# A graph network kernel on one core: order of the first loads, edge tiles woven into the node projection, broadcast one-hots

## The chip, the cores and the metric

The kernel runs on 1 core of one Trainium2 chip. The metric is the device time of one execution in microseconds (us). The kernel before takes 163.65 us, the median of 3 runs (163.24 to 164.01).

## The reference, cut to what matters

128 nodes with 768 features, 2048 edges with 256 features, then two layers. The change touches only the start of the first one (all in float32):

```
h = relu(layernorm(x))
nodes = h @ Wn.T + bn                      # node projection
edge_proj = edge_features @ We.T + be
for l in range(3):
    msgs = nodes[src] + nodes[dst] + edge_proj
    agg = segment_sum(msgs, dst, num_segments=128)
    h = relu(layernorm(concat([nodes, agg]) @ W1[l].T + b1[l]) * g[l] + b[l])
    nodes = h @ W2[l].T + b2[l] + nodes
# then attention over the 128 nodes, a residual, and a graph attention layer
```

## The kernel before, in words

**Float32 by splitting.** A weight tile is split into a high part (rounded to the fast float32 form) and the low rest; activations likewise. A product is three passes of TensorE: high by high, high by low, low by high. The weights arrive as a stream of 26 groups of 1152 KB. Each group is two jobs of 3 x 128 rows by 384 columns. For each job ScalarE makes `w_hi` (`high`, L746), VectorE makes `w_lo` (`low`, L970), and TensorE runs three groups of 3 matmuls (L346, L349, L355). The stream goes through a ring of 8 groups; SyncE (SP) issues its loads in order (L262), and `w_hi` and `w_lo` hold 4 jobs.

**Edges by one-hot products.** Nothing is gathered. The segment sum over `dst` is a product with a one-hot matrix: 16 tiles of 128 edges, `ef_sumT = sum over tiles of ef_tile.T @ onehot(dst)_tile`. Line 393 of `edge_features` does this on TensorE in float32, two matmuls a tile, each of which shows as two instructions in the trace. The count matrix `onehot(src).T @ onehot(dst)` in bfloat16 (L488) replaces `nodes[src]`. VectorE makes the one-hots: 16 `tensor_scalar` compares against an iota row for `dst` (L903, float32) and 16 for `src` (L934, bfloat16). ScalarE casts the float32 one to bfloat16 (L754). Edge features are loaded in four parts of 4 tiles (512 KB each; I call them ef0 to ef3).

**Every engine has a stream written out by hand.** The parts that matter, up to about 30 us:

- SP issues idx, ef0, x, ef1, ef2, weight group 0, ef3, weight group 1; then it waits for `bias_split` and issues nine small loads `brow<-bias_p` (L279), then `we` (L282) and the weight groups from 2 on. ScalarE's own queue issues `bias_sb` (L697) and `small` (L698, 161 KB) at the start.
- TensorE runs 42 filler matmuls on `ones` (`keep_warm`, L366), then ef0 and ef1, `xhat_turn(0)` (L376, six transposes of the normalised x), ef2, the counts (L488), ef3, and then `nodes_product(0, 0)`. That is, in order: `passes_hi(0,0)`, `passes_hi(1,0)`, `turn_counts` (L437 to L440), `nodes_shift(0)` (bias, L336), `passes_lo(0,0)`, `passes_lo(1,0)`, `passes_hi(0,1)`, `passes_lo(0,1)`, `edges_product` (L451 and L452, 24 matmuls), `passes_hi(1,1)`, `nodes_turn` (L382), `passes_lo(1,1)`. The numbers in brackets are the half of the output and the half of the contraction; job 0 is (0,0), job 1 (1,0), job 2 (0,1), job 3 (1,1).
- VectorE: the index cast, `dst` one-hots, the bias split (L909 to L912), statistics of x (L915), `xhat` (L925), `src` one-hots, `countT` out of PSUM (L981), `low(0)`, `low(1)`, `hT_low`, `low(2)`, `hT_low`, then `degree`, `mask` and `vlr` (L988 to L995) from what `turn_counts` left, `low(3)`, and so on.
- ScalarE: `std`, the cast of the `dst` one-hots, the ReLUs that follow the transposes (L710, L712), `high(0)`, `high(1)`, a copy of the edge sums (L760), `high(2)` and on.

From `nodes_product` to the end the streams repeat: three layers of 12 jobs each, attention, and the second layer of the network. Nothing of that is touched.

Of the kernel before, what the change touches and what calls it, by code (L numbers as in the profile page):

```python
# [5 lines left out]
ALU = mybir.AluOpType  # L6
# [11 lines left out]
L = 3  # L18
C = D // 128
HC = C // 2  # L20
# [7 lines left out]
NG = NH1 // ZG  # L28
Z_BANKS, T_BANKS = (6, 7, 0), (4, 5, 6)
EPS = 1e-5  # L30
WARM, REST = 42, 24
SCALE = DH0 ** -0.5
SLOPE = 0.2
MASKED = -1e30
# [22 lines left out]
def build(nc, x, idx, ef, wstream, we, wo, biases, small_in, out):  # L57
    ctx = ExitStack()
    with ctx:
# [3 lines left out]
        def sem(name):  # L63
            return ctx.enter_context(nc.semaphore(name))
# [130 lines left out]
            sem, ["in_x", "in_idx", "in_we", "in_wo", "in_small", "in_bias"])  # L195
        in_brow = [sem(f"in_brow{i}") for i in range(3)]
        in_ef = [sem(f"in_ef{i}") for i in range(4)]
        in_slot = [sem(f"in_slot{i}") for i in range(SLOTS)]
        hi_ready, lo_ready, job_used = sem("hi_ready"), sem("lo_ready"), sem("job_used")
        pool_step = sem("pool_step")  # L200
# [56 lines left out]
        @block.sync  # L257
        def _(sp):
            def load(g):
                if g >= SLOTS:  # L260
                    sp.wait_ge(lo_ready, 2 * (g - SLOTS) + 2)
                sp.dma_start(ring[:, g % SLOTS, :, :], wstream[g]).then_inc(in_slot[g % SLOTS], 16)  # L262

            sp.dma_start(idx_sb[:], idx).then_inc(in_idx, 16)
            for i in range(4):
                es = slice(EF_LOADS[i], EF_LOADS[i + 1])
                sp.dma_start(ef_sb[:, es, :], ef[:, es, :]).then_inc(in_ef[i], 16)
                if i == 0:
                    sp.dma_start(x_sb[:], x).then_inc(in_x, 16)
                if i == 2:  # L270
                    load(0)
            for g in range(1, G_N):
                load(g)
            sp.wait_ge(bias_split, 1)
            r = 0
            for i, rows in enumerate(((L + 1) * C, (L + 1) * C, L * C)):

                for p in range(3):
                    sp.dma_start(brow[32 * i + p:32 * i + p + 1, 0:rows * 128].rearrange("o (r n) -> o r n", n=128),  # L279
                                 bias_p[r:r + rows, p, :]).then_inc(in_brow[i], 16)  # L280
                r += rows
            sp.dma_start(we_sb[:], we).then_inc(in_we, 16)  # L282
            for g in range(G_N, GROUPS):
                load(g)
            for i in range(wo_slots):
                sp.wait_ge(lo_ready, 2 * (GROUPS - SLOTS + i) + 2)
            sp.dma_start(wo_sb[:], wo).then_inc(in_wo, 16)
            for g in (1, 0, 2):
                sp.wait_ge(y0_ready if g == 0 else y_ready, max(g, 1))
                cs = slice(g * ZG * DH1, (g + 1) * ZG * DH1)  # L290
                sp.dma_start(out[:, cs], y[:, cs]).then_inc(stored, 16)
            sp.wait_ge(stored, 16 * NG)


        @block.gpsimd
        def _(pool):
            nc.gpsimd.iota(iota[:], [[1, 128]], base=0, channel_multiplier=0,
                           allow_small_or_imprecise_dtypes=True).then_inc(consts, 1)
            nc.gpsimd.memset(ones[:], 1.0).then_inc(ones_ready, 1)  # L299
            nc.gpsimd.memset(ones_f[:], 1.0).then_inc(ones_ready, 1)  # L300
            nc.gpsimd.memset(eps[:], EPS).then_inc(consts, 1)
            nc.gpsimd.memset(ident[:], 0.0).then_inc(pool_step, 1)
            pool.wait_ge(pool_step, 1)
            nc.gpsimd.affine_select(out=ident[:], in_=ident[:], compare_op=ALU.not_equal, fill=1.0, base=0,
                                    pattern=[[-1, 128]], channel_multiplier=1).then_inc(consts, 1)
            nc.gpsimd.memset(wbd[:], 0.0).then_inc(wbd_zero, 1)
            nc.gpsimd.memset(vlr[:], 0.0).then_inc(wbd_zero, 1)
            pool.wait_ge(consts, 3)
            nc.gpsimd.tensor_copy(identb[:], ident[:]).then_inc(identb_ready, 1)
            nc.gpsimd.memset(a_parts[:], 0.0).then_inc(a_parts_zero, 1)  # L310
            nc.gpsimd.memset(sel[:], 0.0).then_inc(sel_ready, 1)
            for part in range(3):
                pool.wait_ge(sel_ready, 1 + part)
                nc.gpsimd.affine_select(out=sel[:], in_=sel[:], compare_op=ALU.not_equal, fill=1.0, base=-32 * part,
                                        pattern=[[-1, 2 * NH1]], channel_multiplier=1).then_inc(sel_ready, 1)

            pool.wait_ge(lo_ready, JOBS)
            nc.gpsimd.memset(ft[:, :, DH1:DH1 + 1], 1.0).then_inc(ft_ones, 1)

            pool.wait_ge(scaled, 1)  # L320
            pool.wait_ge(x1_ready, 2)
            cs = slice(0, ZG * DH1)
            nc.gpsimd.tensor_tensor(y[:, cs], y[:, cs], res[:, 0:ZG, :].rearrange("p h o -> p (h o)"),
                                    ALU.add).then_inc(scaled, 1)
            pool.wait_ge(scaled, 2)
            nc.gpsimd.tensor_scalar(y[:, cs], y[:, cs], 0.0, None, ALU.max).then_inc(scaled, 1)
            pool.wait_ge(scaled, 3)
            nc.gpsimd.tensor_tensor(y[:, cs], y[:, cs], x1[:, cs], ALU.add).then_inc(y0_ready, 1)
# [3 lines left out]
        def _(pe):  # L332
# [72 lines left out]
            def nodes_product(ver, j0):  # L405

                def passes_hi(half, part):
                    products_hi(banks[2 + half], j0 + 2 * part + half,
                                [hT_hi[:, part * HC + i, :] for i in range(HC)],
                                hT_hi_ready, C * ver + part * HC, start=ver == 0 and part == 0)  # L410

                def passes_lo(half, part):
                    products_lo(banks[2 + half], j0 + 2 * part + half,
                                [hT_lo[:, part * HC + i, :] for i in range(HC)], (hT_lo_ready, 2 * ver + part + 1),
                                stop=part == 1)

                passes_hi(0, 0)
                passes_hi(1, 0)
                if ver == 0:
                    turn_counts()  # L420
                    nodes_shift(0)
                passes_lo(0, 0)
                passes_lo(1, 0)
                passes_hi(0, 1)
                passes_lo(0, 1)
                if ver == 0:
                    edges_product()
                passes_hi(1, 1)
                nodes_turn(ver, 0)
                passes_lo(1, 1)  # L430
# [48 lines left out]
                         (agg_lo_ready, 2 * l + part + 1), stop=part == 1)  # L479

            edge_features(range(0, ET // 2))
            pe.wait_ge(consts, 3)
            xhat_turn(0)
            edge_features(range(ET // 2, ET - 4))

            pe.wait_ge(onehot_b, 2)
            for j in range(ET):
                mm = pe.matmul(banks[6][:, 0:128], oh_srcb[:, j, :], oh_dstb[:, j, :], start=j == 0, stop=j == ET - 1)  # L488
            mm.then_inc(count_psum, 1)
            edge_features(range(ET - 4, ET)).then_inc(ef_psum, 1)  # L490
            nodes_product(0, 0)

            for l in range(L):
# [201 lines left out]
        @block.scalar  # L695
        def _(act):
            act.dma_start(bias_sb[:], biases).then_inc(in_bias, 16)  # L697
            act.dma_start(small[:], small_in).then_inc(in_small, 16)  # L698

            def std_of(n):  # L700
                act.wait_ge(stats_ready, n + 1)
# [48 lines left out]

            nc.scalar.activation(spare[:], eps[:], ACT.Sqrt)
            act.wait_ge(onehot_f, 4)
            std_of(0)
            nc.scalar.copy(oh_dstb[:], oh_dst[:]).then_inc(onehot_b, 1)  # L754
            turned_relus(0)
            high(0)
            high(1)
            act.wait_ge(ef_psum, 1)
            for k in range(2):
                ins = nc.scalar.copy(ef_sumT[:, k, :], banks[k][:, 0:128])  # L760
            ins.then_inc(ef_ready, 1)
            high(2)
            high(3)
            high(J_N)
            nodesT_high(0, 0)
# [122 lines left out]
        def _(dve):  # L888
# [10 lines left out]
            dve.wait_ge(in_idx, 16)  # L899
            dve.wait_ge(consts, 3)  # L900
            link(V.tensor_copy(idxf[:], idx_sb[:]))
            for j in range(ET):
                ins = V.tensor_scalar(oh_dst[:, j, :], iota[:], idxf[:, 1, j:j + 1], None, ALU.is_equal)  # L903
                if j + 1 in EF_LOADS:
                    ins.then_inc(onehot_f, 1)


            dve.wait_ge(in_bias, 16)
            link(V.tensor_copy(bias_p[:, 0, :], bias_sb[:]))  # L909
            link(V.tensor_tensor(bias_r[:, 0, :], bias_sb[:], bias_p[:, 0, :], ALU.subtract))  # L910
            link(V.tensor_copy(bias_p[:, 1, :], bias_r[:, 0, :]))
            V.tensor_tensor(bias_p[:, 2, :], bias_r[:, 0, :], bias_p[:, 1, :], ALU.subtract).then_inc(bias_split, 1)  # L912

            def stats_half(half, src):
                return V.bn_stats(stats[:, half, :], src)  # L915
# [14 lines left out]
            link(stats_half(1, x_sb[:, HF:D]))  # L930
            aggregate_stats()
            normalise(0, [x_sb[:, 0:HF], x_sb[:, HF:D]])
            for j in range(ET):
                ins = V.tensor_scalar(oh_srcb[:, j, :], iota[:], idxf[:, 0, j:j + 1], None, ALU.is_equal)  # L934
            ins.then_inc(onehot_b, 1)

            def nodes_out(ver, half):
                hs = slice(half * HF, (half + 1) * HF)
# [290 lines left out]
```

## Time and profile before

| | us |
|---|---|
| median of 3 runs | 163.65 (163.24 to 164.01) |
| the profiled execution | 163.95 |
| its span in the trace | 162.1 |
| TensorE busy | 151.5 (93%) |
| VectorE busy | 134.7 (83%) |
| ScalarE busy | 109.4 (67%) |
| GpSimd busy | 5.1 (3%) |

The span is what the trace covers; 1.85 us of the profiled execution's time lie around it. Rows are given in us from the start of the span. In the names of engines PE is TensorE's matmuls, PEld its weight loads, DVE VectorE, ACT ScalarE, POOL GpSimd, and SPq and ACTq are the queues from which SyncE and ScalarE issue transfers.

### The profile page before, as it was taken

The page shows a single profiled execution, that of the slowest core. Times are in us where ns is not written, and L with a number is a line of the kernel's source. Part 1 is how long each engine was busy: PE and PEld are TensorE (multiplying, and loading weights), DVE is VectorE, ACT ScalarE, POOL GpSimd, SP SyncE. Part 2 cuts the span into 40 slices and gives each one's busy share as a digit, 9 for nine tenths or more (in the row PEclk, how much of TensorE's full clock was granted, in tenths as well). Part 3 has the DMA queues.
Part 4 walks back from the last instruction along what each step waited for, and adds up shares of the span by engine and source line. Part 5 has one row for each costly group of instructions (what it writes and reads, how often), then busy time and mean ns, then how long its engine had stood idle before and what let it go on. Part 6 is the DMA issues. An engine that isn't in the chain of part 4 may idle for free.

```text
span 162.1 us, 2705 instructions
## 1 busy us (share of the span) xinstructions
PE 151.5 (93%) x1017; PEld 137.1 (85%) x1017; DVE 134.7 (83%) x225; ACT 109.4 (67%) x183; POOL 5.1 (3%) x22
## 2 busy tenths in 40 slices
PE   6699999999989999989999989999999999979990
PEld 6689898999779899869899869898989969966780
DVE  3786797999889999779999888995968996473974
ACT  3059632897594898595797677687694887247870
POOL 6000000000000000000000000000000000000023
PEclk9999999999999999999999999999999999999997
DMA  4999999999999999948879850089800000000002
GB/s 94 334 420 401 325 416 430 427 425 418 427 414 430 420 412 339 391 193 291 291 291 302 354 221 0 0 190 200 198 0 0 2 0 4 0 0 4 0 0 97
DMA packets 5826, 37.13 MB, mean 229 GB/s; under 512 B 1044, under 2 KB 1622, under 8 KB 2390
## 3 DMA queue, kind: packets, MB, share of 16 engines
q1 hardware_dynamic: 5593, 36.77, 60.7%
q10 hardware_dynamic: 221, 0.20, 0.5%
q8 instruction: 8, 0.13, 0.3%
q14 instruction: 4, 0.03, 0.1%
HBM read 36.52 MB, written 0.39 MB: 228 GB/s over the span
## 4 chain that ended last, share of the span: by engine, by line
PE 77%; DVE 9%; DMA 7%; ACT 2%; SPq 2%; issue 1%; DVEq 0%
PE bank L346 18%; PE bank L355 17%; PE bank L349 17%; DMA shared<-ef 7%; DVE xhat L925 3%; PE bank L471 2%; PE bank L336 2%; PE bank L579 2%; PE bank L575 2%; PE bank L583 2%; PE bank L382 2%; DVE stats L915 1%; PE bank L376 1%; PE bank L393 1%; PE bank L681 1%
## 5 line engine op out<-in xcount | busy, mean ns | idle before, releaser
L970 DVE TENSOR_TENSOR w_lo<-ring,w_hi 128x1152 fp32r<-128x1152 f32 x52 | 68.9, 1351 | 3.1 <-ACT w_hi L746 2.9
L746 ACT CAST w_hi<-ring 128x1152 fp32r<-128x1152 f32 x52 | 58.7, 1158 | 8.0 <-PE bank L355 4.4
L346 PE MATMUL bank<-w_hi,aggT_hi 128*128 128x384 f32 x84 | 19.9, 344 | 0.0
L349 PE MATMUL bank<-w_lo,aggT_hi 128*128 128x384 f32 x84 | 19.3, 337 | 0.0
L355 PE MATMUL bank<-w_hi,aggT_lo 128*128 128x384 f32 x84 | 18.9, 340 | 0.0
L346 PE MATMUL bank<-w_hi,nodesT_hi 128*128 128x384 f32 x72 | 17.8, 355 | 0.0
L349 PE MATMUL bank<-w_lo,nodesT_hi 128*128 128x384 f32 x72 | 16.4, 335 | 0.0
L355 PE MATMUL bank<-w_hi,nodesT_lo 128*128 128x384 f32 x72 | 16.4, 335 | 0.0
L346 PEld LDWEIGHTS bank<-w_hi,aggT_hi 128*128 128x128 f32 x84 | 14.7, 188 | 0.6 <-ACT aggT_hi L712 0.5
L349 PEld LDWEIGHTS bank<-w_lo,aggT_hi 128*128 128x128 f32 x84 | 14.9, 188 | 0.2 <-DVE w_lo L970 0.2
L355 PEld LDWEIGHTS bank<-w_hi,aggT_lo 128*128 128x128 f32 x84 | 14.6, 188 | 0.3 <-issue 0.3
L346 PEld LDWEIGHTS bank<-w_hi,nodesT_hi 128*128 128x128 f32 x72 | 12.0, 188 | 2.0 <-ACT nodesT_hi L725 1.3
L349 PEld LDWEIGHTS bank<-w_lo,nodesT_hi 128*128 128x128 f32 x72 | 12.9, 188 | 0.0
L355 PEld LDWEIGHTS bank<-w_hi,nodesT_lo 128*128 128x128 f32 x72 | 12.8, 188 | 0.0
L366 PE MATMUL bank<-ones 128*128 128x128 bf16 x142 | 11.4, 247 | 1.3 <-POOL ones L299 1.3
L366 PEld LDWEIGHTS bank<-ones 128*128 128x128 bf16 x142 | 10.2, 113 | 2.5 <-POOL ones L299 1.2
L725 ACT CAST nodesT_hi<-bank 128x384 fp32r<-128x384 f32 x8 | 3.8, 480 | 11.5 <-PE bank L382 11.5
L702 ACT ACTIVATE std<-mv,eps 128x1 f32<-128x1 f32 x5 | 1.5, 294 | 14.1 <-DVE mv L918 14.1
L393 PE MATMUL bank<-shared 128*128 128x128 f32 x64 | 8.0, 278 | 1.8 <-DMA shared<-ef 1.8
L393 PEld LDWEIGHTS bank<-shared 128*128 128x128 f32 x64 | 7.4, 192 | 2.3 <-issue 2.3
L376 PE MATMUL bank<-ident,xhat 128*128 128x128 f32 x30 | 6.1, 295 | 2.9 <-DVE xhat L925 1.8
L1077 DVE TENSOR_TENSOR w_lo<-ring,w_hi 96x1536 fp32r<-96x1536 f32 x4 | 7.0, 1753 | 1.6 <-ACT w_hi L813 1.5
(150 smaller groups left out, 218.1 us busy)
## 6 DMA issues: line engine op xcount, KB each, us to landing
ring<-wstream SPq DMA_DIRECT2D x26, 1152.0 KB, 10.2
ring<-wo SPq DMA_DIRECT2D x1, 2304.0 KB, 13.2
shared<-ef SPq DMA_DIRECT2D x4, 512.0 KB, 7.8
we_sb<-we SPq DMA_DIRECT2D x1, 768.0 KB, 6.1
x_sb<-x SPq DMA_DIRECT2D x1, 384.0 KB, 6.5
out<-ring SPq DMA_DIRECT2D x3, 128.0 KB, 1.7
small<-small_in ACTq DMA_DIRECT2D x1, 161.0 KB, 5.9
brow<-bias_p SPq DMA_DIRECT2D x6, 6.0 KB
```

Of the source, the lines that this page charges most:

```text
L336: pe.matmul(bank[:, 0:HF], ones[p:p + 3, :], brow[p:p + 3, c + at:c + at + HF], start=start, stop=False)
L346: pe.matmul(bank[:, 0:HF], his[i], w_hi[:, js, i, :], start=start and i == 0, stop=False)
L349: pe.matmul(bank[:, 0:HF], his[i], w_lo[:, js, i, :], start=False, stop=False)
L355: mm = pe.matmul(bank[:, 0:HF], los[i], w_hi[:, j % JSLOTS, i, :], start=False, stop=stop and i == JU - 1)
L366: pe.matmul(banks[bank][:, 0:128], ones[:], ones[:], start=True, stop=True)
L376: mm = pe.transpose(turned(n, c)[1], xhat[:, c * 128:(c + 1) * 128], ident[:])
L393: mm = pe.matmul(banks[k][:, 0:128], ef_sb[:, j, k * 128:(k + 1) * 128], oh_dst[:, j, :], start=j == 0, stop=j == ET - 1)
L725: nc.scalar.copy(nodesT_hi[:, half * HC:(half + 1) * HC, :], bank3(4 + half, HC)).then_inc(nodesT_hi_ready, 1)
L746: nc.scalar.copy(w_hi[:, j % JSLOTS, :, :], ring[:, g % SLOTS, part * JU:(part + 1) * JU, :]).then_inc(hi_ready, 1)
L925: V.tensor_scalar(xhat[:, a * 128:b * 128], halves[half][:, at:at + (b - a) * 128], mv[:, 0:1], rstd[:, 0:1], ALU.subtract, ALU.mult).then ...
L970: V.tensor_tensor(w_lo[:, j % JSLOTS, :, :], ring[:, g % SLOTS, part * JU:(part + 1) * JU, :], w_hi[:, j % JSLOTS, :, :].bitcast(F32), ALU ...
L1077: V.tensor_tensor(wo_lo[:, k % 3, :, :], wo_chunk(k), wo_hi[:, k % 3, :, :].bitcast(F32), ALU.subtract).then_inc(wo_lo_ready, 1)
```

## The change

Seven edits, all at the start of the kernel:

- SP's order becomes idx, ef0, x, ef1, the first half of weight group 0 (with a semaphore of its own, `in_first`), its second half, ef2, ef3, weight group 1, `small`, `we`, and the groups from 2 on. SP no longer waits for anything before the ring is full, and `small` leaves ScalarE's queue.
- The bias split moves from VectorE to GpSimd, and GpSimd issues the nine `brow` loads, once weight group 0 has landed.
- VectorE makes the one-hots with 4 + 1 `tensor_tensor` compares of broadcast operands (128x512 four times for `dst`, 128x2048 once for `src`) in place of 32 `tensor_scalar` compares; the `src` one now comes ahead of the statistics of x.
- TensorE: ef0, ef1, counts, `xhat_turn(0)`, then `nodes_product` with ef2 after `passes_hi(0,0)` and ef3 after `passes_hi(1,0)`.
- `turn_counts` and `nodes_shift(0)` move from behind `passes_hi(1,0)` to behind `passes_hi(0,1)`.
- ScalarE: the cast of the one-hots comes ahead of `std`; `high(0)` comes ahead of the ReLUs and waits for the first half of group 0 alone; `high(1)` sits between the first three ReLUs and the other six; `high(2)` comes ahead of the copy of the edge sums.
- 30 filler matmuls at the start in place of 42.

```diff
-WARM, REST = 42, 24
+WARM, REST = 30, 24
@@ sync
             sp.dma_start(idx_sb[:], idx).then_inc(in_idx, 16)
-            for i in range(4):
-                es = slice(EF_LOADS[i], EF_LOADS[i + 1])
-                sp.dma_start(ef_sb[:, es, :], ef[:, es, :]).then_inc(in_ef[i], 16)
-                if i == 0:
-                    sp.dma_start(x_sb[:], x).then_inc(in_x, 16)
-                if i == 2:
-                    load(0)
-            for g in range(1, G_N):
-                load(g)
-            sp.wait_ge(bias_split, 1)
...
+            load_edges(0)
+            sp.dma_start(x_sb[:], x).then_inc(in_x, 16)
+            load_edges(1)
+            sp.dma_start(ring[:, 0, 0:JU, :], wstream[0][:, 0:JU, :]).then_inc(in_first, 16)
+            sp.dma_start(ring[:, 0, JU:GU, :], wstream[0][:, JU:GU, :]).then_inc(in_slot[0], 16)
+            load_edges(2)
+            load_edges(3)
+            load(1)
+            sp.dma_start(small[:], small_in).then_inc(in_small, 16)
             sp.dma_start(we_sb[:], we).then_inc(in_we, 16)
@@ gpsimd
+            pool.wait_ge(in_bias, 16)
+            nc.gpsimd.tensor_copy(bias_p[:, 0, :], bias_sb[:]).then_inc(bias_split, 1)
...
+            pool.wait_ge(bias_split, 4)
+            pool.wait_ge(in_slot[0], 16)
+            r = 0
+            for i, rows in enumerate(((L + 1) * C, (L + 1) * C, L * C)):
+
+                for p in range(3):
+                    pool.dma_start(brow[32 * i + p:32 * i + p + 1, 0:rows * 128].rearrange("o (r n) -> o r n", n=128),
+                                   bias_p[r:r + rows, p, :]).then_inc(in_brow[i], 16)
+                r += rows
@@ tensor, nodes_product
                 passes_hi(0, 0)
+                if ver == 0:
+                    edge_features(range(ET // 2, ET - 4))
                 passes_hi(1, 0)
+                if ver == 0:
+                    edge_features(range(ET - 4, ET)).then_inc(ef_psum, 1)
+                passes_lo(0, 0)
+                passes_lo(1, 0)
+                passes_hi(0, 1)
                 if ver == 0:
                     turn_counts()
                     nodes_shift(0)
-                passes_lo(0, 0)
-                passes_lo(1, 0)
-                passes_hi(0, 1)
                 passes_lo(0, 1)
@@ tensor
             edge_features(range(0, ET // 2))
-            pe.wait_ge(consts, 3)
-            xhat_turn(0)
-            edge_features(range(ET // 2, ET - 4))
-
             pe.wait_ge(onehot_b, 2)
             for j in range(ET):
                 mm = pe.matmul(banks[6][:, 0:128], oh_srcb[:, j, :], oh_dstb[:, j, :], start=j == 0, stop=j == ET - 1)
             mm.then_inc(count_psum, 1)
-            edge_features(range(ET - 4, ET)).then_inc(ef_psum, 1)
+            pe.wait_ge(consts, 3)
+            xhat_turn(0)
             nodes_product(0, 0)
@@ scalar
-            act.dma_start(small[:], small_in).then_inc(in_small, 16)
...
             act.wait_ge(onehot_f, 4)
+            nc.scalar.copy(oh_dstb[:], oh_dst[:]).then_inc(onehot_b, 1)
             std_of(0)
-            nc.scalar.copy(oh_dstb[:], oh_dst[:]).then_inc(onehot_b, 1)
-            turned_relus(0)
-            high(0)
+            act.wait_ge(in_first, 16)
+            nc.scalar.copy(w_hi[:, 0, :, :], ring[:, 0, 0:JU, :]).then_inc(hi_ready, 1)
+            turned_relu(0, 0, None, hT_hi, hT_hi_ready)
             high(1)
+            turned_relu(0, 0, None, hT, hT_ready)
+            turned_relu(0, 1, None, hT, hT_ready)
+            act.wait_ge(hT_ready, C)
+            nc.scalar.copy(hT_hi[:, HC:C, :], hT[:, HC:C, :]).then_inc(hT_hi_ready, HC)
+            high(2)
             act.wait_ge(ef_psum, 1)
...
-            high(2)
             high(3)
@@ vector
-            for j in range(ET):
-                ins = V.tensor_scalar(oh_dst[:, j, :], iota[:], idxf[:, 1, j:j + 1], None, ALU.is_equal)
...
+            def one_hot(dst, side, js):
+                n = js.stop - js.start
+                return V.tensor_tensor(dst[:, js, :], iota[:].unsqueeze(1).to_broadcast([128, n, 128]),
+                                       idxf[:, side, js].unsqueeze(2).to_broadcast([128, n, 128]), ALU.is_equal)
+
+            for i in range(4):
+                one_hot(oh_dst, 1, slice(EF_LOADS[i], EF_LOADS[i + 1])).then_inc(onehot_f, 1)
+            one_hot(oh_srcb, 0, slice(0, ET)).then_inc(onehot_b, 1)
```

## Rows read from the trace of the kernel before

**Rows 1.** The page, chain that ended last, shares of the span by engine.

```profile
PE 77%; DVE 9%; DMA 7%; ACT 2%; SPq 2%; issue 1%; DVEq 0%
```

**Rows 2.** Windows: stretch, busy us of PE, PEld, DVE, ACT, POOL, PEclk, DMA share, GB/s.

```profile
10.00:20.00 10.00, 9.83 (x86) 9.29 (x84) 7.50 (x24) 8.12 (x17) 0.00 (x0) 1.00 0.98 370
20.00:30.00 10.00, 10.00 (x66) 9.04 (x66) 8.77 (x22) 4.29 (x5) 0.00 (x0) 1.00 1.01 425
```

**Rows 3.** Timeline of TensorE, 0 to 17 us: start, length, instructions, idle before them.

```profile
1.25 4.66 PE L366 MATMUL bank<-ones 128*128 128x128 bf16 x42 [1.25 <-POOL ones L299]
...
7.27 2.02 PE L393 MATMUL bank<-shared 128*128 128x128 f32 x16 [1.35 <-DMA shared<-ef]
...
9.57 2.02 PE L393 MATMUL bank<-shared 128*128 128x128 f32 x16 [0.27 <-DMA shared<-ef]
...
11.43 0.82 PE L376 MATMUL bank<-ident,xhat 128*128 128x128 f32 x6
...
12.08 1.95 PE L393 MATMUL bank<-shared 128*128 128x128 f32 x16
...
13.87 1.06 PE L488 MATMUL bank<-shared 128*128 128x128 bf16 x16
...
15.09 2.02 PE L393 MATMUL bank<-shared 128*128 128x128 f32 x16 [0.17 <-DMA shared<-ef]
...
16.87 0.77 PE L346 MATMUL bank<-w_hi,aggT_hi 128*128 128x384 f32 x3
```

**Rows 4.** Timeline of TensorE, 17 to 29 us.

```profile
19.06 0.27 PE L437 MATMUL bank<-ident,countT 128*128 128x128 f32 x1
...
20.01 0.49 PE L336 MATMUL bank<-brow,ones 3*128 3x384 bf16 x2
...
23.15 0.38 PE L451 MATMUL bank<-ef_sumT,we_sb 128*128 128x128 f32 x2
...
25.74 0.77 PE L346 MATMUL bank<-w_hi,aggT_hi 128*128 128x384 f32 x3
...
28.24 0.79 PE L346 MATMUL bank<-w_hi,nodesT_hi 128*128 128x384 f32 x3
```

**Rows 5.** Timeline of VectorE, 2 to 23 us.

```profile
2.95 3.22 DVE L903 TENSOR_SCALAR shared<-iota,idxf 128x128 f32<-128x128 bf16 x16
...
8.18 1.16 DVE L915 BATCH_NORM_STATS2 stats<-x_sb 128x6 f32<-128x384 f32 x2 [0.97 <-DMA x_sb<-x]
...
14.96 0.29 DVE L981 COPY countT<-bank 128x128 f32<-128x128 f32 x1 [1.29 <-PE bank L488]
...
21.26 0.28 DVE L988 COPY degree<-bank 128x128 f32<-128x128 f32 x1
...
21.66 0.51 DVE L995 COPY vlr<-bank 64x6 f32<-64x6 f32 x4
```

**Rows 6.** Timeline of ScalarE, 9 to 24 us.

```profile
9.88 1.88 ACT L754 CAST shared<-shared 128x2048 bf16<-128x2048 f32 x1
...
11.95 0.61 ACT L710 ACTIVATE aggT_hi<-bank 128x128 fp32r<-128x128 f32 x3 [0.19 <-PE bank L376]
...
23.30 1.15 ACT L746 CAST w_hi<-ring 128x1152 fp32r<-128x1152 f32 x1 [2.75 <-DMA ring<-wstream]
```

**Rows 7.** Groups by form: count, then busy us in all and mean ns of one.

```profile
L970 DVE TENSOR_TENSOR w_lo<-ring,w_hi 128x1152 fp32r<-128x1152 f32 x52 | 68.9, 1351 | 3.1 <-ACT w_hi L746 2.9
...
L1067 DVE TENSOR_TENSOR shared<-shared,prec 128x512 f32<-128x512 f32 x2 | 1.4, 693 | 0.1
...
L309 POOL CAST identb<-ident 128x128 bf16<-128x128 f32 x1 | 0.3, 294 | 0.0
```

**Rows 8.** Timeline of the two issuing queues.

```profile
1.38 0.37 ACTq L698 DMA_DIRECT2D small<-small_in  x1
...
7.24 7.08 SPq L279 DMA_DIRECT2D brow<-bias_p  x9
```

**Rows 9.** Weight group 1 alone, issued at 4.56: us from issue to landing.

```profile
DMA to landing us min/median/max: 13.7/13.7/13.7
```

More of the change, by code:

```diff
@@ L197, in build @@
         in_ef = [sem(f"in_ef{i}") for i in range(4)]
+        in_first = sem("in_first")
         in_slot = [sem(f"in_slot{i}") for i in range(SLOTS)]
@@ L262, in load, with load_edges @@
                 sp.dma_start(ring[:, g % SLOTS, :, :], wstream[g]).then_inc(in_slot[g % SLOTS], 16)
-            sp.dma_start(idx_sb[:], idx).then_inc(in_idx, 16)
-            for i in range(4):
+            def load_edges(i):
                 es = slice(EF_LOADS[i], EF_LOADS[i + 1])
                 sp.dma_start(ef_sb[:, es, :], ef[:, es, :]).then_inc(in_ef[i], 16)
-                if i == 0:
-                    sp.dma_start(x_sb[:], x).then_inc(in_x, 16)
-                if i == 2:
-                    load(0)
-            for g in range(1, G_N):
-                load(g)
-            sp.wait_ge(bias_split, 1)
[L275 to L281, printed above, removed]
+            sp.dma_start(idx_sb[:], idx).then_inc(in_idx, 16)
+            load_edges(0)
[7 more added lines that the diff above has]
+            sp.dma_start(small[:], small_in).then_inc(in_small, 16)
             sp.dma_start(we_sb[:], we).then_inc(in_we, 16)
@@ L315, in _ @@
                                         pattern=[[-1, 2 * NH1]], channel_multiplier=1).then_inc(sel_ready, 1)
+            pool.wait_ge(in_bias, 16)
+            nc.gpsimd.tensor_copy(bias_p[:, 0, :], bias_sb[:]).then_inc(bias_split, 1)
+            pool.wait_ge(bias_split, 1)
+            nc.gpsimd.tensor_tensor(bias_r[:, 0, :], bias_sb[:], bias_p[:, 0, :], ALU.subtract).then_inc(bias_split, 1)
+            pool.wait_ge(bias_split, 2)
+            nc.gpsimd.tensor_copy(bias_p[:, 1, :], bias_r[:, 0, :]).then_inc(bias_split, 1)
+            pool.wait_ge(bias_split, 3)
+            nc.gpsimd.tensor_tensor(bias_p[:, 2, :], bias_r[:, 0, :], bias_p[:, 1, :], ALU.subtract).then_inc(bias_split, 1)
+            pool.wait_ge(bias_split, 4)
[6 more added lines that the diff above has]
+                r += rows
             pool.wait_ge(lo_ready, JOBS)
@@ L901, in _ @@
             link(V.tensor_copy(idxf[:], idx_sb[:]))
-            for j in range(ET):
-                ins = V.tensor_scalar(oh_dst[:, j, :], iota[:], idxf[:, 1, j:j + 1], None, ALU.is_equal)
[L904 to L912, printed above, removed]
+            def one_hot(dst, side, js):
[5 more added lines that the diff above has]
+            one_hot(oh_srcb, 0, slice(0, ET)).then_inc(onehot_b, 1)
             def stats_half(half, src):
@@ L932, in _ @@
             normalise(0, [x_sb[:, 0:HF], x_sb[:, HF:D]])
-            for j in range(ET):
-                ins = V.tensor_scalar(oh_srcb[:, j, :], iota[:], idxf[:, 0, j:j + 1], None, ALU.is_equal)
-            ins.then_inc(onehot_b, 1)
             def nodes_out(ver, half):
```

## The prediction

> **What bounds the kernel now.** I read the chain first: TensorE holds 77% of it [rows 1]. The windows show where: between 10 and 20 us it is busy 9.83 of 10 us, between 20 and 30 us all 10 [rows 2], and after that the streams are untouched by the change. So the change can move the end only by moving the moment at which TensorE has finished the start-up work. I take one anchor, the first matmul of `passes_hi(1,1)`, at 25.74 us [rows 4]: all work that the change reorders lies ahead of it, and behind it the order is the same. What the anchor moves by, the end moves by, if the next stage does not give it back.
>
> Then the timeline up to the anchor. TensorE's first real work begins at 7.27, released by the landing of ef0; it waits again 0.27 us for ef1 at 9.57 and 0.17 us for ef3 at 15.09 [rows 3]. The reader should see how little idle time there is: from 7.27 to 25.74 is 18.47 us, while the pieces add up to about 17.7 (four edge blocks of 1.86, each the distance 9.57 to 11.43; transposes 0.65; counts 0.89, 1.06 less the 0.17 by which such a block outlasts its successor's start; nine groups of three matmuls from 0.52, 4.8 with the 0.09 that the first one lost; `turn_counts` 0.95, the distance 19.06 to 20.01; biases 0.43; edge product 2.59, 23.15 to 25.74) [rows 3, 4]. The nine groups are `passes_hi(0,0)`, `(1,0)`, `(0,1)` at two each, and three of `passes_lo`. No order of this work can win more than the 0.75 us of gaps plus whatever ef0 lands earlier.
>
> **Part by part: loads.** In the first microseconds the 161 KB of `small` travel on ScalarE's queue beside ef0 and x [rows 8]. At the 425 GB/s of a full stretch [rows 2] that is 0.39 us; the change puts them behind group 1. I take ef0 at 6.8 instead of 7.2, x at 7.8 instead of 8.15, ef1 at 9.1 instead of 9.5. Bounds: 0 if the early loads are held by something else (x lands late on its own account, [rows 5]), 0.8 if the empty stretch also closes. Group 1 holds 1152 KB, 2.8 us at that rate, and lands at 4.56 + 13.7 = 18.3 [rows 9]; its data are preceded by the same loads as before but `small`, so I expect 17.9. The halves of group 0 I put at 10.5 and 11.9 (ef1 plus 1.4 each), ef2 at 13.2 and ef3 at 14.5 (1.3 for each 512 KB). SP's nine `brow` issues cost 7.08 us of its queue [rows 8], and `we` and group 2 are issued behind them; ScalarE waits 2.75 us for group 2 until 23.30 [rows 6]. That goes, but ScalarE's next work there feeds a job that TensorE starts at 28.24 [rows 4], 4 us later, so it is worth nothing at the anchor. Group 2 would land about 1 us sooner.
>
> **VectorE.** `dst` compares took 3.22 us for 16 [rows 5]. The nearest row for a broadcast compare is the broadcast multiply of 128x512 at 693 ns; the slope from it to 128x1152 at 1351 ns is 1.03 ns a column [rows 7]. So 4 x 0.69 = 2.8, and 0.69 + 1536 x 0.00103 = 2.3 us for `src`. They end at 2.95 + 2.8 + 2.3 = 8.05, x landing at 7.8. Statistics, `std` and `xhat` follow as before (the first `xhat` 2.8 us behind the statistics' start), so the transposes could begin near 10.9. They are not wanted before 11.85, so 0.9 us covers a compare that costs up to 11% of the whole more, or GpSimd disturbing VectorE.
>
> **GpSimd.** Four short operations replace VectorE's. Their nearest row is a 294 ns cast [rows 7]; even at 1 us each they end by 9, beside work. Nothing before shows a transfer issued from GpSimd; the nearest are SP's nine, 0.79 us each [rows 8]. The first three, all that `nodes_shift(0)` needs, would be issued by 11.9 + 2.4 = 14.3 and land by 17, for a use at 22.1. Bounds: nothing gained, and a loss only if one issue takes over 3 us. The Trainium skill, "DMA: Bandwidth & Descriptors", in its section on queues, rings and completion order, says that each DMA engine takes turns between the queues that have work for it. By it `brow` passes SP's backlog, and the sum stays as it is; if instead it had to wait for all that SP has queued by then, `nodes_shift(0)` would wait too, which is part of D below.
>
> **TensorE, step by step.** ef0 at 6.8 ends at 8.7; TensorE waits for ef1 until 9.1 (0.4 lost). ef1 ends at 10.96, the counts at 11.85. ScalarE's cast (1.88 us [rows 6]) has been done since about 7.7. Now two branches. Transposes from 11.85; the first ReLU follows them by 0.52 (11.43 to 11.95 [rows 3, 6]) and takes 0.2, so `passes_hi(0,0)` starts at 12.62 and its high pass ends near 13.2. VectorE copies `countT` 1.09 behind the counts' start (13.87 to 14.96 [rows 3, 5]), at 12.05; then `low(0)` runs 12.36 to 13.71. **TensorE waits for it until 13.75**: 0.12 + 0.55 of new idle time, which before was covered by the counts and ef3. Then low weights to 14.28, ef2 to 16.14, `passes_hi(1,0)` to 17.19 (`high(1)` 12.9 to 14.1, `low(1)` to 15.5: covered), ef3 to 19.05, two `passes_lo` to 20.1. `passes_hi(0,1)` needs `high(2)` by 20.1 and `low(2)` by 20.6; with group 1 at 17.9 they end at 19.1 and 20.45: just in time. It ends at 21.14, `turn_counts` at 22.09, the biases at 22.52, `passes_lo(0,1)` at 23.04. VectorE's `degree` to `vlr` take 0.91 (21.26 to 22.17 [rows 5]) and now start only when `turn_counts` has drained, 22.2, so the edge product can start at 23.1 to 23.15. Before, 2.6 us of passes covered that; now one bias and one pass do. The product ends 2.59 later: the anchor is at **25.7**, against 25.74.
>
> So the earlier start (0.45) and the two removed waits (0.27 and 0.17) are paid back by three new ones: ef1 0.4, ReLU and `low(0)` 0.67 less the 0.09 that the first pass lost before, `vlr` 0.1. Behind the anchor, VectorE runs about 1 us later than before: `low(3)` to 24.5, `diag` and `mixT`, `nodes_out(0,0)` to 25.7, edge outputs, `low(4)` to 27.9. TensorE wants the last at 28.8, and `nodes_turn` wants `nodes_out` at 26.8. Both are covered, with 0.9 us left.
>
> **Sum.** 163.95 - 0.0 = 163.9 for the profiled execution, and on the scale of the medians (0.3 lower) 163.65, rounded 163.7. 0.5%, about what a measurement of this kernel can tell from no change, is 0.8 us.
>
> **The filler matmuls** have a price that the sum lacks. The 42 took 4.66 us, 0.111 each, the pace of 128 columns at the lower clock level of 1.2 GHz (0.107), though the page grants 1.00 there; the 16 counts, of the same width, took 1.06, 0.066 each [rows 3]: the upper level, 2.4 GHz. ef0 at 7.27 took 2.02, as did ef3 at 15.09 [rows 3]. So the clock had risen by 7.27, behind 4.66 us of dense work. Thirty end at 1.25 + 3.3 = 4.6, 2.2 us before ef0 lands. Below, case B.
>
> **Rivals.**
>
> - **A, 50%: as summed,** 163.7, with the unknown landings 163.2 to 164.2.
> - **B, 22%: slower, the clock has not risen when ef0 lands.** Then ef0's block runs at half pace, 3.7 instead of 1.86, less the 0.4 it would have waited for ef1: +1.4, about 165.1. If ef1's block is slow too, +3.3. It decides if the clock is still at its lower level when ef0 lands; for it speaks that the only rise in the trace came behind 4.66 us, against it that the rise may have come early in them, unseen. The Trainium skill, "TensorE: Matmul & The Clock Gate", on the warm-up, says activity releases the clock and the moment varies from run to run; by it runs of the changed kernel would scatter by over 1 us.
> - **C, 18%: faster, the loads come much earlier.** ef0 at 6.4 and ef1 behind it without a gap (8.3): 0.8 earlier than A, and the chain behind follows, group 1 included: 162.8.
> - **D, 10%: a late landing holds TensorE in the woven part.** Group 1 still at 18.3 or later, or `brow` behind it: +0.2 to +1.5; 164.5. For it speaks that `low(2)` has 0.15 us of cover.
>
> **Numbers.** Point 163.7. Range 162.7 to 165.2, from C to B with one slow block. Faster by over 0.5% (below 162.8): half of C and a little, 0.17. Slower (above 164.5): B and half of D, 0.29. Within: 0.54.
>
> **What would show it.** In the profile after: ef0's block starts near 6.8 and takes 2.0 us (A) or over 3 (B); the first `w_lo` pass waits for VectorE until about 13.75; group 1's landing, 17.9 or less; TensorE's wait ahead of the edge product under 0.2; the anchor at 25.7. C shows as the first edge block before 6.5. The forecast is wrong if the pieces of TensorE's work are not as incompressible as the distances say, if the clock falls or rises elsewhere, or if something far behind 28 us moves.

## The result and the profile after

The changed kernel takes **165.08 us** (median of 4 runs, 164.93 to 165.60) against 163.69 us (4 runs, 163.24 to 164.01): a ratio of 1.0075, 95% interval 1.0047 to 1.0103. It is 0.75% slower, 1.4 us. The profiled execution took 165.12 us, with a span of 163.3 in place of 162.1.

The page of the changed kernel, its slices of TensorE and its clock:

```profile
PE   6599999999989999989999989999999999979990
...
PEclk9969999999999999999999999999999999999997
```

One slice is 4.1 us. The third, from 8.2 us on, has a granted clock of 0.6. In no slice of the profile before is it under 0.9 until the last one. The windows of the same execution, one microsecond each (columns as in [rows 2]):

```profile
7.00:8.00 1.00, 1.00 (x10) 1.00 (x10) 1.00 (x2) 0.38 (x1) 1.00 (x1) 0.90 0.99 354
8.00:9.00 1.00, 1.00 (x7) 1.00 (x6) 0.93 (x3) 0.00 (x0) 0.74 (x3) 0.50 1.01 395
9.00:10.00 1.00, 1.00 (x7) 1.00 (x7) 0.60 (x3) 0.29 (x1) 0.00 (x0) 0.50 1.02 415
10.00:11.00 1.00, 1.00 (x6) 1.00 (x6) 0.48 (x2) 0.79 (x1) 0.00 (x0) 0.50 0.97 398
11.00:12.00 1.00, 1.00 (x11) 0.99 (x10) 0.00 (x0) 0.36 (x1) 0.00 (x0) 0.89 1.06 435
```

TensorE is busy all the time, but from about 7.8 us (the 0.90 of the first window) to 11.2 us (the 0.89 of the last) it runs at 0.50, 1.2 GHz, and takes 6 or 7 matmuls in a microsecond where it took 10. The timeline of TensorE in the changed kernel, the lines that answer to [rows 3, 4]:

```profile
1.27 3.32 PE L380 MATMUL bank<-ones 128*128 128x128 bf16 x30 [1.27 <-POOL ones L296]
...
6.62 5.44 PE L407 MATMUL bank<-shared 128*128 128x128 f32 x32 [2.04 <-DMA shared<-ef]
...
11.90 1.06 PE L502 MATMUL bank<-shared 128*128 128x128 bf16 x16
...
13.75 0.76 PE L360 MATMUL bank<-w_hi,aggT_hi 128*128 128x384 f32 x3
...
14.60 0.79 PE L363 MATMUL bank<-w_lo,aggT_hi 128*128 128x384 f32 x3
...
24.04 0.46 PE L469 MATMUL bank<-ef_sumT,we_sb 128*128 128x128 f32 x2
...
26.71 0.77 PE L360 MATMUL bank<-w_hi,aggT_hi 128*128 128x384 f32 x3
```

ef0 and ef1 take 5.44 us together, where [rows 3] has 2.02 each. The anchor, `passes_hi(1,1)`, is at 26.71 in place of 25.74: 0.97 later. That is most of the 1.2 us by which the span grew. The rest, about 0.2, comes later. VectorE's statistics of layer 0 and layer 1 show it; the first fence is the kernel before, the second the changed one:

```profile
42.97 0.57 DVE L915 BATCH_NORM_STATS2 stats<-bank 128x6 f32<-128x384 f32 x1 [0.31 <-PE bank L355]
...
68.01 0.56 DVE L915 BATCH_NORM_STATS2 stats<-bank 128x6 f32<-128x384 f32 x1 [0.78 <-PE bank L355]
```

```profile
43.96 0.57 DVE L932 BATCH_NORM_STATS2 stats<-bank 128x6 f32<-128x384 f32 x1 [0.32 <-PE bank L369]
...
69.28 0.56 DVE L932 BATCH_NORM_STATS2 stats<-bank 128x6 f32<-128x384 f32 x1 [0.77 <-PE bank L369]
```

25.04 us before, 25.32 after, for the same instructions. In that stretch ScalarE, in the changed kernel, does this (timeline):

```profile
47.43 2.21 ACT L726 ACTIVATE hT<-bank,small 128x128 f32<-128x128 f32 x6
50.03 0.51 ACT L735 CAST aggT_hi<-hT 128x384 fp32r<-128x384 f32 x1 [0.40 <-ACT hT L726]
```

It idles 0.40 us ahead of a cast whose input it has made itself. In the kernel before the same cast followed its ReLUs after 0.08:

```profile
46.44 2.21 ACT L712 ACTIVATE hT<-bank,small 128x128 f32<-128x128 f32 x6
48.73 0.51 ACT L721 CAST aggT_hi<-hT 128x384 fp32r<-128x384 f32 x1
```

TensorE's next high pass, which needs that cast, starts 1.26 us behind the pass ahead of it in the changed kernel (49.43 to 50.69) and 1.05 before (48.44 to 49.49).

So there are two things to explain: a loss of about 1 us at the start, and one of 0.2 to 0.3 near 50 us.

**Theories.** The clock: 30 fillers end at 4.6, TensorE has nothing to do for 2.0 us, and the clock is low in the edge blocks. The rival: the woven order, GpSimd's loads or VectorE's later chain cost the time, and the low clock only coincides.

### The profile page after: what moved, and what is told of

It is laid out like the page before. It is cut to its first block, busy times and chain, and to the rows that moved or that the text cites. A ratio compares the mean times of both kernels' runs of the same rounds, so it can differ in the third digit from the quotient of the medians.

```text
span 163.3 us, 2655 instructions
## 1 busy us (share of the span) xinstructions
PE 152.2 (93%) x1005; PEld 137.1 (84%) x1005; DVE 132.7 (81%) x194; ACT 109.5 (67%) x183; POOL 14.6 (9%) x35
## 4 chain that ended last, share of the span: by engine, by line
PE 81%; DVE 10%; DMA 3%; ACT 2%; issue 1%; SPq 0%; DVEq 0%
PE bank L360 18%; PE bank L363 17%; PE bank L369 17%; PE bank L407 6%; DVE xhat L942 3%; DMA shared<-ef 3%; PE bank L489 2%; PE bank L350 2%; PE bank L594 2%; PE bank L590 2%; PE bank L598 2%; PE bank L396 2%; DVE stats L932 1%; PE bank L390 1%; PE bank L696 1%
## 5 line engine op out<-in xcount | busy, mean ns | idle before, releaser
L760 ACT CAST w_hi<-ring 128x1152 fp32r<-128x1152 f32 x51 | 57.8, 1159 | 7.0 <-PE bank L369 4.4
L380 PE MATMUL bank<-ones 128*128 128x128 bf16 x130 | 10.1, 240 | 1.3 <-POOL ones L296 1.3
L407 PE MATMUL bank<-shared 128*128 128x128 f32 x64 | 9.3, 312 | 2.0 <-DMA shared<-ef 2.0
L380 PEld LDWEIGHTS bank<-ones 128*128 128x128 bf16 x130 | 9.0, 109 | 2.5 <-POOL ones L296 1.3
L407 PEld LDWEIGHTS bank<-shared 128*128 128x128 f32 x64 | 9.1, 227 | 2.2 <-issue 2.2
```

The lines of the kernel that those rows point to most:

```text
L380: pe.matmul(banks[bank][:, 0:128], ones[:], ones[:], start=True, stop=True)
L407: mm = pe.matmul(banks[k][:, 0:128], ef_sb[:, j, k * 128:(k + 1) * 128], oh_dst[:, j, :], start=j == 0, stop=j == ET - 1)
L760: nc.scalar.copy(w_hi[:, j % JSLOTS, :, :], ring[:, g % SLOTS, part * JU:(part + 1) * JU, :]).then_inc(hi_ready, 1)
```

## Experiments

All ratios are against the kernel before on the same chip, which stayed at 163.6 to 163.7 us. Experiments 1 to 4, 5 to 8 and 9 to 11 ran on three chips.

**1. The changed kernel with 42 fillers.**

```diff
-WARM, REST = 30, 24
+WARM, REST = 42, 24
```

> The changed kernel with 42 filler matmuls again, all else as changed. Clock theory (the 1.4 us come from TensorE running at its lower clock level while it does ef0 and ef1, because 30 fillers leave it idle for 2 us): the 32 edge instructions that took 5.44 us take about 4.2, the windows show the full clock from the first edge on, and the time falls to 163.6 to 164.1 us. Rival (the cost lies in the woven order, in GpSimd's loads or in the later VectorE chain): no more than 0.3 us back, 164.8 or more.

Measured: 163.99 us (11 runs, 163.66 to 165.49), ratio 1.002, interval 1.0001 to 1.0038. TensorE's timeline:

```profile
1.27 4.08 PE L380 MATMUL bank<-ones 128*128 128x128 bf16 x42 [1.27 <-POOL ones L296]
...
6.38 2.02 PE L407 MATMUL bank<-shared 128*128 128x128 f32 x16 [1.03 <-DMA shared<-ef]
...
8.74 2.02 PE L407 MATMUL bank<-shared 128*128 128x128 f32 x16 [0.34 <-DMA shared<-ef]
...
10.60 1.06 PE L502 MATMUL bank<-shared 128*128 128x128 bf16 x16
...
12.45 0.76 PE L360 MATMUL bank<-w_hi,aggT_hi 128*128 128x384 f32 x3
...
13.31 0.80 PE L363 MATMUL bank<-w_lo,aggT_hi 128*128 128x384 f32 x3
...
25.43 0.77 PE L360 MATMUL bank<-w_hi,aggT_hi 128*128 128x384 f32 x3
```

Both edge blocks take 2.02, the counts start at 10.60 in place of 11.90, and the anchor is 1.28 earlier. 1.1 of the 1.4 us are back by twelve fillers that compute nothing. The clock theory holds for the loss at the start; what stays is 0.3 us over the kernel before, although this anchor is 0.31 **ahead** of its 25.74.

**2. The kernel before with 30 fillers.**

```diff
-WARM, REST = 42, 24
+WARM, REST = 30, 24
```

> The kernel before with 30 filler matmuls, all else as before. Clock theory: the gap between filler and ef0 is even longer here (4.6 to 7.2), so the clock is at its lower level for part of the first edge blocks and the time rises by 0.8 to 1.6 us, to 164.5 to 165.3. Rival: the fillers do not matter, 163.7, within 0.3 us.

Measured: 164.26 us (12 runs, 163.74 to 165.63), ratio 1.0046, interval 1.0026 to 1.0066. So the fillers matter without any other edit, but the median lies below what was expected: only five of the twelve runs are over 164.6. The profiled execution (165.38 us) is one of these:

```profile
1.26 3.38 PE L366 MATMUL bank<-ones 128*128 128x128 bf16 x30 [1.26 <-POOL ones L299]
...
6.87 6.48 PE L393 MATMUL bank<-shared 128*128 128x128 f32 x32 [2.23 <-DMA shared<-ef]
```

6.48 us for the two blocks, and `passes_hi(1,1)` at 27.15, 1.41 behind [rows 4]. The fillers (0.113 us each) and the edge blocks both went at the pace of the lower level, so here, other than in the changed kernel's trace, the clock had not risen when ef0 landed. With 30 fillers the time differs from run to run, by 1.9 us over the twelve; the traces suggest that it is how long the lower clock lasts.

**3 and 4. 54 fillers, without and with the first low tile moved.** The second of the two also has

```diff
+            low(0)
             dve.wait_ge(count_psum, 1)
             V.tensor_copy(countT[:], banks[6][:, 0:128]).then_inc(count_ready, 1)
-            low(0)
```

> The changed kernel with 54 fillers, enough to reach ef0's landing at 6.6 at the lower clock level (54 x 0.107 = 5.8 us from 1.26 on). Clock theory: as with 42 or better by up to 0.3, and the five timed runs lie closer together; 163.5 to 164.0. It costs up to 0.4 us if the fillers outlast the landing. Rival: 164.8 or more.

> As the one with 54 fillers, and VectorE makes the first low weight tile ahead of the copy of the counts, not behind it. If the wait for that tile in the woven order (0.41 us in the changed kernel's trace) is on the path, as the prediction's working has it, the time is 0.3 to 0.6 us lower than with 54 fillers alone, 163.0 to 163.5. If the path at that point goes by ef1, ef2 or group 1 landing instead, no difference.

Measured: 164.71 us (164.14 to 164.80), interval 1.0037 to 1.0067, and 164.46 us (163.93 to 164.97), interval 1.0027 to 1.0058. More fillers are worse than 42, by 0.7 us: the forecast missed its size. The two traces differ in when the clock rose, and the fillers show it: 54 of them took 4.55 us in the one and 5.49 in the other, where they ended at 6.76, later than ef0 started in the other traces of the changed kernel (6.05 to 6.62). In the first trace group 1 landed late: ScalarE starts on it at 18.01, against 16.94 in experiment 1, TensorE waits 0.29 us for `w_lo` at 20.6, and the anchor is 26.02. I cannot say how the 0.7 us divide. The move of the tile looked worth 0.25, with 6 and 8 runs that overlap.

**5. 42 fillers and the first low tile moved** (the diff above on experiment 1).

> The changed kernel with 42 fillers, and VectorE makes the first low weight tile ahead of the copy of the counts. In the trace with 42 fillers TensorE waits about 0.4 us for that tile at 12.9. If that wait is on the path: edges of tile 8 start 0.3 to 0.4 us sooner and the time is 163.5 to 163.8, against 163.99. If group 1's landing (about 16.9) is next: no more than 0.1 us.

Measured: 163.65 us (12 runs, 163.28 to 163.88), ratio 0.999, interval 0.9973 to 1.0007; 0.34 less than experiment 1. TensorE's timeline:

```profile
8.87 2.02 PE L407 MATMUL bank<-shared 128*128 128x128 f32 x16 [0.27 <-DMA shared<-ef]
...
12.58 0.76 PE L360 MATMUL bank<-w_hi,aggT_hi 128*128 128x384 f32 x3
...
13.18 0.70 PE L363 MATMUL bank<-w_lo,aggT_hi 128*128 128x384 f32 x3
...
25.19 0.77 PE L360 MATMUL bank<-w_hi,aggT_hi 128*128 128x384 f32 x3
```

ef1 came 0.13 later than in experiment 1, the low pass nevertheless 0.13 earlier: 0.60 behind the high pass in place of 0.86. The wait for VectorE's first tile was on the path; the anchor came 0.24 earlier.

**6. 42 fillers and ScalarE's stream shifted.** On experiment 1:

```diff
             nc.scalar.activation(spare[:], eps[:], ACT.Sqrt)
+            for i in range(8):
+                nc.scalar.activation(spare8[:, i:i + 1], eps[:], ACT.Sqrt)
```

> The changed kernel with 42 fillers and eight tiny activations more at ScalarE's start, where it waits anyway, so that every later instruction of ScalarE sits eight places further on. In all traces of the changed order ScalarE idles 0.4 us before the cast at L735 in the first layer, near 49 us, and the stretch between the last statistics of layers 0 and 1 takes 25.3 us in place of 25.04. If that comes from where instructions lie in ScalarE's stream: the idle time leaves that cast and the stretch falls to 25.05 or moves elsewhere, time 163.7 or so. If it comes from what the data path is doing there (transfers, VectorE's lag): it stays, 164.0.

Measured: 163.68 us (12 runs, 163.37 to 165.05), interval 0.9978 to 1.0025, 0.31 less than experiment 1. ScalarE's timeline, and VectorE's statistics:

```profile
47.65 2.20 ACT L727 ACTIVATE hT<-bank,small 128x128 f32<-128x128 f32 x6
49.93 0.52 ACT L736 CAST aggT_hi<-hT 128x384 fp32r<-128x384 f32 x1
```

```profile
44.18 0.57 DVE L935 BATCH_NORM_STATS2 stats<-bank 128x6 f32<-128x384 f32 x1 [0.33 <-PE bank L370]
...
69.25 0.57 DVE L935 BATCH_NORM_STATS2 stats<-bank 128x6 f32<-128x384 f32 x1 [0.80 <-PE bank L370]
```

The 0.40 us of idle time are gone, and the stretch is 25.07, as before the change. Eight instructions more on ScalarE make the kernel faster. The idle time is not chance: it is there, 0.39 to 0.41 us, in all eight traces of the changed kernel and its variants whose ScalarE stream is not shifted, and in none of the three whose stream is (experiments 6, 10 and 11). The other reading that was on record, transfers or VectorE's lag, would have left it in place. What fits is that it depends on where instructions lie in ScalarE's stream, which the change had moved by a few places. One rival is left: `spare8` also moves the tensors allocated behind it, `hT` and `aggT_hi` among them, by 32 bytes. The change itself moved no tensor, so their place did not bring the idle time in, but no run separates the two for its going. That it is the fetching of instructions is my reading; no record of the wait itself shows it.

This profiled execution (165.05 us) also shows that 42 fillers are no guarantee. Its windows:

```profile
8.00:9.00 1.00, 1.00 (x7) 1.00 (x7) 0.93 (x3) 0.00 (x0) 0.76 (x3) 1.00 0.99 400
9.00:10.00 1.00, 1.00 (x6) 1.00 (x6) 0.60 (x3) 0.29 (x1) 0.00 (x0) 1.00 1.02 410
11.00:12.00 1.00, 1.00 (x12) 1.00 (x11) 0.00 (x0) 0.26 (x1) 0.00 (x0) 1.00 1.03 422
```

The granted clock reads 1.00, but 6 or 7 matmuls in a microsecond is the pace that the changed kernel has at 0.50, and 12 that of the upper level. So at the start of a trace the pace has to be read, not the column of the clock. By the pace, ef0 began at the lower level here, as in the traces of experiments 2, 7 and 9. In experiment 1 one run of eleven, and here two of twelve, are over 164.8.

**7. 42 fillers, edge blocks in TensorE's old order.** ef2 behind the transposes, the counts, ef3, then the projection; all loads in the new order, and `turn_counts` and the biases at their new place.

```diff
                 passes_hi(0, 0)
-                if ver == 0:
-                    edge_features(range(ET // 2, ET - 4))
                 passes_hi(1, 0)
-                if ver == 0:
-                    edge_features(range(ET - 4, ET)).then_inc(ef_psum, 1)
...
             edge_features(range(0, ET // 2))
+            pe.wait_ge(consts, 3)
+            xhat_turn(0)
+            edge_features(range(ET // 2, ET - 4))
             pe.wait_ge(onehot_b, 2)
...
             mm.then_inc(count_psum, 1)
-            pe.wait_ge(consts, 3)
-            xhat_turn(0)
+            edge_features(range(ET - 4, ET)).then_inc(ef_psum, 1)
             nodes_product(0, 0)
```

> The changed kernel with 42 fillers, but TensorE takes the edge tiles in the order of before (ef2 behind the transposes, counts, ef3, then the node projection). The loads keep the new order, in which ef2 and ef3 land near 12.7 and 14.2. My theory: the weave only makes the new load order bearable; without it TensorE waits about 1 us for ef2, and passes_hi(1,1) starts near 26.3 in place of 25.43: time 164.5 to 165. Rival: TensorE's total work decides and the order does not matter, 164.0.

Measured: 165.01 us (6 runs, 164.86 to 165.28), interval 1.0045 to 1.0096.

```profile
6.57 5.71 PE L407 MATMUL bank<-shared 128*128 128x128 f32 x32 [0.64 <-DMA shared<-ef]
12.12 0.82 PE L390 MATMUL bank<-ident,xhat 128*128 128x128 f32 x6
13.06 2.02 PE L407 MATMUL bank<-shared 128*128 128x128 f32 x16
...
26.64 0.77 PE L360 MATMUL bank<-w_hi,aggT_hi 128*128 128x384 f32 x3
```

This execution had the low clock in ef0 and ef1 too, and even so TensorE came too early for ef2, which starts 0.94 behind the transposes and not 0.65 as in [rows 3]. With ef2 at 13.06 instead of 12.08, the anchor is 0.90 late. If the wait for ef2 swallows most of what the clock does to ef0 and ef1, the narrow scatter of the six runs fits; no trace with the clock up shows it. By the medians the weave is worth about 1 us beside the new load order, which puts both halves of group 0 ahead of ef2; what it would be worth with the old one was not run.

**8. Experiment 5 with `turn_counts` and the biases ahead of `passes_lo(0,0)`.**

> As the one with 42 fillers and the first low tile first, and turn_counts with the biases moved ahead of passes_lo(0,0), behind ef3. If the wait for degree, mask and vlr ahead of the edge product (0.1 us forecast) is on the path, 0.1 to 0.3 us come back against that kernel, 163.3 to 163.6; and TensorE has other work while group 1 lands. Rival: the biases or the counts' copy are late there, no gain.

Measured: 164.02 us (12 runs, 163.51 to 164.45), interval 0.999 to 1.0027. Its trace has the anchor at 25.07, 0.12 ahead of experiment 5, and its profiled execution is its fastest run; the median is 0.37 slower. The forecast missed, and the cause is open.

**9. The changed kernel with its 30 fillers, started later.**

```diff
             pe.wait_ge(ones_ready, 1)
+            pe.wait_ge(in_idx, 16)
             keep_warm(5, WARM)
```

> The changed kernel as it is, with its 30 fillers, but TensorE starts them only when idx has landed (2.7 us), so that they end near 6.0 and ef0 follows within 0.7 us. If the idle gap between filler and ef0 is what costs: most runs at 163.9 to 164.3, few above 165. If the number of fillers is what counts: as the changed kernel, 164.9 to 165.6.

Measured: 164.07 us (12 runs, 163.75 to 164.46), interval 1.0004 to 1.0041.

```profile
2.90 3.36 PE L380 MATMUL bank<-ones 128*128 128x128 bf16 x30 [2.90 <-DMA idx_sb<-idx]
6.30 4.77 PE L408 MATMUL bank<-shared 128*128 128x128 f32 x32
```

The same 30 fillers, 1.6 us later, win back 1.0 of the 1.4 us. So the number by itself was not the fault: when the fillers end, or how long TensorE then stands idle ahead of ef0, is. The idle time alone does not decide a single execution, though: ef0 began at half pace behind 0.56 us of it in experiment 6 and 0.64 in experiment 7, and at full pace behind 1.35 in [rows 3]. Here too ef0 began at half pace (4.77 for two blocks), at a price that ef1's landing mostly hides: the counts start at 10.90, against 10.60 in experiment 1.

**10 and 11. The repairs together:** 42 fillers, first low tile moved, ScalarE's stream shifted; and the same with 46 fillers.

> The changed kernel with 42 fillers, the first low tile ahead of the counts' copy, and ScalarE's stream shifted by eight tiny instructions. If the two gains are of separate places, they add: 163.65 less 0.3, 163.2 to 163.5, which would be below the kernel before by 0.1 to 0.3%. If the second was chance: 163.65.

> As the one before, with 46 fillers. They end at 6.2 at the lower clock level, just ahead of ef0 at 6.4 to 6.6: the same time or 0.1 less, with fewer runs above 164.5. If even four more delay ef0, as 54 seem to have done, 0.2 more.

Measured: 163.26 us (12 runs, 162.99 to 164.84), ratio 0.9993, interval 0.9972 to 1.0015; and **163.35 us** (12 runs, 163.02 to 164.00), ratio 0.9974, interval 0.9954 to 0.9994, against 163.61 for the kernel before in the same comparison. By the medians the gains add. The version with 42 has the lower median, but three of its runs are near 164 or above, and its interval holds 1; the one with 46 is the only one whose interval lies below the kernel before, and narrowly. It beats both, by a quarter of a per cent over the old one and 1% over the changed one. Its profiled execution also lost 0.37 us between the statistics of layers 1 and 2 (25.44 us, in the other traces 25.02 to 25.09), where five groups of three matmuls followed each other by 0.60 us and not by 0.52; the cause of that is open.

## Why the prediction was right or wrong

The forecast was 163.7 with a range to 165.2, and the time is 165.08. The direction that I held likeliest, no change, did not come; **rival B** did, with the price that it gave (+1.4, about 165.1).

- **What failed was the clock in the sum.** The sum priced ef0 and ef1 at the upper level throughout: 4.16 us from ef0's start to the counts, where the changed kernel took 5.28 (6.62 to 11.90). I gave the opposite 22%. The working had the gap of 2.2 us in it (it is 2.0: 4.6 to 6.6), and the only evidence that the clock would hold was 42 fillers with a shorter gap.
- **B's mechanism was right in kind, but not for this trace.** I described the risk as a clock that has not risen when ef0 lands. In the changed kernel's trace ef0 began at the upper pace (10 matmuls in the window from 7 us), and the clock fell at about 7.8 us, 1.2 us after TensorE had taken up work again. It had not risen early in the fillers either: 30 took 3.32 us, 0.111 each, the pace of the lower level to the end. B as written is what the traces of experiments 2, 6, 7 and 9 show. By the Trainium skill, "TensorE: Matmul & The Clock Gate", on the warm-up, it is activity that releases the clock. The fall in the middle of busy time shows that a stretch of work does not by itself keep it up. Of the scatter of over 1 us that I read out of that page, the four runs of the changed kernel show 0.67, the twelve of experiment 2 1.9.
- **The price of B.** One block at half pace less ef1's wait, 1.4, was on the profiled execution against a sum of zero. Experiment 1 puts it at 1.28 at the anchor and 1.1 in the medians. That B's number fits to 0.02 us is luck: it was priced for another course of the clock, and case A under it was 0.3 too slow at the anchor and missed 0.28 later. The price for two slow blocks, +3.3, was too high: in experiment 2's trace nearly all of both went at half pace, and its anchor is 1.41 late.
- **Case A's steps**, which experiment 1 shows free of the clock: ef0 at 6.38 (6.8 forecast), ef1 at 8.74 (9.1), counts 10.60 (10.96), the low pass waiting for VectorE until 13.31 (13.75), the product at 22.75 (23.15), the anchor at 25.43 (25.7). All 0.3 to 0.4 early, because the loads came that much sooner, and the distances between them right to 0.1. The summary of the steps did not close, by 0.2: 0.89 won (0.45, 0.27 and 0.17) against 1.08 lost (0.4, 0.58 and 0.1). The wait for `low(0)` was worth 0.3 when experiment 5 took it away.
- **"Behind the anchor the order is the same", so the end moves with it,** failed by 0.28 us: same order, same data, but ScalarE's stream had shifted (experiment 6).
- **Rivals C and D.** C had a part: the loads were early, but not by 0.8. D did not come; group 1 was issued at 4.95 and landed 12.0 later, at 16.95, a microsecond ahead of the forecast.
- **VectorE's compares:** 4.81 us for all five against 5.1. **GpSimd** was mis-sized: its bias split was to end by 9 at 1 us each at worst. It did end at 8.9, but with one operation of 2.35; that was covered by 3.3 us of waiting for group 0.
- **GpSimd's loads** took 0.5 us each to issue and 5.2 to 7.4 us to land, where I had allowed 2.7 for landing. `we`, in SP's queue since 6.37, landed at 20.8; `brow` was issued from 12.17 on. The first bias ran at 22.88, without a wait. The first of them, issued at 12.17, had landed by 19.6 at the latest, ahead of `we`. That `brow` passed SP's backlog is what the Trainium skill, "DMA: Bandwidth & Descriptors", on queues, rings and completion order, says of engines that take turns between queues.

## What to carry to other kernels

When filler matmuls end matters as much as how many there are: 30 that ended 2 us ahead of the first real work cost 1.1 us, the same 30 started 1.6 us later nearly nothing. It is no guarantee for a single execution: with 42, some still began at the lower pace. So when loads or fillers at the start are moved, look at the idle time between them and at the pace of the first real matmuls, over several executions. And when a stretch that the change never touched grows by a few tenths, look for an engine that idles ahead of an input of its own; a shift of its instruction stream may be all that it needs.

## What the runs showed of the hardware that I had not expected

- The lower clock can begin 1.2 us after work has resumed and last while TensorE is fully busy: granted 0.50 in the windows from 8 to 11, at 100% busy.
- At the start of a trace the granted clock can read 1.00 while the pace is that of the lower level: 6 or 7 matmuls a microsecond in experiment 6, as in the changed kernel at 0.50.
- A GpSimd `tensor_tensor` of 66x128 took 2.35 us while VectorE ran its broadcast compares (until 7.74), and another one, with a bfloat16 output, 0.42 when VectorE had gone on to statistics. The timeline of GpSimd:

```profile
5.68 2.35 POOL L317 TENSOR_TENSOR bias_r<-bias_sb,bias_p 66x128 f32<-66x128 f32 x1
8.09 0.29 POOL L319 CAST bias_p<-bias_r 66x128 bf16<-66x128 f32 x1
8.46 0.42 POOL L321 TENSOR_TENSOR bias_p<-bias_r,bias_p 66x128 bf16<-66x128 f32 x1
```

  The Trainium skill, "GPSIMD Engine Reference", in its key points, says that it shares its SBUF interfaces with VectorE and contends with instructions that have two SBUF inputs, which the compares have; the rows agree, though no run here separates the two.
- ScalarE lost 0.40 us at one instruction in the first layer (eight traces), or did not (three), depending on eight tiny instructions 47 us earlier.
